# A sandwich of causal and windowed attention on one core: the loops of both main stages announce their jump back at the head of each iteration

**Profiler page.** How to read it: one execution, slowest core, us unless ns; L and a number is a source line. 1 busy time by engine, 2 the same in 40 slices (tenths; PEclk the granted TensorE clock), 3 DMA queues, 4 the chain that set the end, 5 groups by cost and what they waited for, 6 DMA issues and landing times. The chain is left out here.

```text
span 2320.0 us, 57840 instructions
## 1 busy us (share of the span) xinstructions
PE 2048.2 (88%) x20476; PEld 1354.5 (58%) x20476; DVE 1819.0 (78%) x3455; ACT 1634.9 (70%) x3312; POOL 1381.1 (60%) x2090
## 2 busy tenths in 40 slices
PE   2999999999999369999999999899999999999971
PEld 1555555555554256666666666566666666666641
DVE  2788788788786376988888888896898898798746
ACT  1676676676676266887787787786877787777745
POOL 3688787787786564655655655554564564564403
PEclk8999999999999579999999999999999999999985
DMA  1010000000000011010010010111011001001013
GB/s 35 2 28 16 16 24 19 16 18 26 15 15 20 28 48 32 18 34 18 18 34 18 18 34 18 28 34 31 18 25 28 19 20 32 18 18 34 18 37 110
DMA packets 50539, 60.13 MB, mean 26 GB/s; under 512 B 8144, under 2 KB 43392, under 8 KB 48256
## 3 DMA queue, kind: packets, MB, share of 16 engines
q1 hardware_dynamic: 50304, 56.58, 9.8%
HBM read 17.90 MB, written 8.39 MB: 11 GB/s over the span
## 5 line engine op out<-in xcount | busy, mean ns | idle before, releaser
L985 POOL TENSOR_TENSOR b_part_b<-b_raw,b_tabs 128x256 f32<-128x256 f32 x512 | 431.7, 874 | 345.6 <-ACT b_raw L1044 310.9
L994 POOL TENSOR_TENSOR b_qk<-b_qk,b_part_b 128x1024 f32<-128x1024 f32 x128 | 332.5, 2598 | 270.2 <-DVE b_qk L1144 263.0
L1144 DVE TENSOR_TENSOR b_qk<-b_raw,b_tabs 128x512 f32<-128x512 f32 x256 | 301.8, 1218 | 0.1
L1245 PE MATMUL b_work<-b_w_high,b_h_high 128*128 128x512 f32 x384 | 191.2, 498 | 31.0 <-DVE b_h_low L1134 19.2
L476 POOL TENSOR_SCALAR_AFFINE_SELECT a_probs<-a_probs 128x256 f32<-128x256 f32 x512 | 207.5, 418 | 0.0
L425 POOL TENSOR_TENSOR a_idle<-a_idle 128x1 f32<-128x1 f32 x432 | 84.7, 196 | 197.7 <-ACT a_probs L519 131.2
L1272 PE MATMUL b_work<-ident,b_qk 128*128 128x128 f32 x1024 | 162.1, 290 | 42.0 <-issue 32.0
L690 PE MATMUL a_work<-a_probs,a_v 128*32 128x512 f32 (+3 forms) x2048 | 182.2, 452 | 7.1 <-POOL a_probs L476 7.0
L1319 PEld LDWEIGHTS b_work<-b_v_even,b_pT 128*64 128x64 f32 x2048 | 140.8, 141 | 79.4 <-issue 76.7
L1272 PEld LDWEIGHTS b_work<-ident,b_qk 128*128 128x128 f32 x1024 | 127.1, 149 | 87.7 <-issue 65.1
L1065 ACT ACTIVATE b_probs<-b_sb,b_neg_max 128x128 f32<-128x128 f32 x512 | 147.9, 384 | 41.4 <-DVE b_neg_max L1166 41.0
(11 more groups left out here) (211 smaller groups left out, 5642.7 us busy)
## 6 DMA issues: line engine op xcount, KB each, us to landing
b_v_even<-b_v SPq DMA_DIRECT2D x32, 528.0 KB, 4.4
b_v_even<-b_v SPq DMA_DIRECT2D x32, 396.0 KB, 5.8
a_x_in<-in_L_attn_x SPq DMA_DIRECT2D x16, 256.0 KB, 3.5
a_x_again<-in_L_attn_x SPq DMA_DIRECT2D x16, 256.0 KB, 3.5
x_scratch<-a_x SPq DMA_DIRECT2D x16, 256.0 KB, 2.4
out<-c_y SPq DMA_DIRECT2D x4, 1024.0 KB, 5.4
b_w_raw<-in_L_ffn_wqkv SPq DMA_DIRECT2D x2, 768.0 KB, 4.3
b_tabs<-tab SPq DMA_DIRECT2D x2, 512.0 KB, 4.0
```

Of the source, the lines that this page charges most:

```text
L985: last = pool.tensor_tensor(part_b[:, x, :].rearrange("p (h d) -> p h d", d=DH)[:, :, lo:lo + DH // 2], raw[:, i % 2, x, :].rearrange("p ( ...
L994: pool.tensor_tensor(qk[:, i], qk[:, i], part_b[:], ALU.add).then_inc(c_made, 1)
L1144: last = dve.tensor_tensor(qk[:, i, x, :].rearrange("p (h d) -> p h d", d=DH), raw[:, i % 2, x, :].rearrange("p (h d) -> p h d", d=DH), ta ...
L1245: pe.matmul(x, h_high[:, t], w_high[:, cols], start=True, stop=False)
```

**Timings so far.**

- median of 3 runs: 2320.09 us
- the profiled execution: 2322.1 us
- its span, first to last instruction: 2320.0 us
- mean granted TensorE clock: 0.948
- TensorE matmuls busy: 2048.2 us (88%)
- DVE busy: 1819.0 us (78%)
- ACT busy: 1634.9 us (70%)
- POOL busy: 1381.1 us (60%)

**Computes.**

```python
x = x + layernorm(attn(layernorm(x)))     # 16 heads of 8, 4 groups of keys and values, rope, causal
x = x + layernorm(ffn(layernorm(x)))      # DEPTH = 2 layers
# attn: q, k, v = x @ W + b; scores = rope(q) @ rope(k).T / sqrt(8), causal mask; softmax(scores) @ v @ Wo + bo
# one layer of ffn:
h = shift_token(x)                        # the upper 64 features come from the token before
q, k, v = split(h @ wqkv)                 # 8 heads of 64
q, k = rotary_xpos(l2norm(q) * qs, l2norm(k) * ksc)
x = x + local_attention(q, k, v) @ wo     # windows of 64 tokens, each sees itself and the one before
h = layernorm(shift_token(x)) * lg + lb
a, g = split(h @ w1 + b1)
x = x + (a * gelu(g)) @ w2 + b2
```

**Change tried.**

`walk` no longer calls the loop of the engine but the one of the whole program, restricted to the same engine, and sets `hint_back_edge`. The loop's bounds, its step, its body and its engine are the same.

```diff
@@ -110,7 +110,7 @@
     for l in range(plan.depth):
         for b in range(3):
             step(l, b, b % 2)
-        with eng.Fori(3, B - 2, 2) as b:
+        with eng.bass.Fori(3, B - 2, 2, engines=[eng.engine], hint_back_edge=True) as b:
             step(l, b, 1)
             step(l, b + 1, 0)
         step(l, B - 1, 1)
```

**Estimate beforehand.** The prediction took TensorE, busy 88%, as the bound, stalling at 15 jumps back. From 2322.1 us profiled, minus 62.4 for the jumps plus 1.5 left over, it got 2261.2 us, hence a median of 2259 us, range 2254 to 2278 us.

**After the run.** Faster: a run takes 2.6% less time than it did.

The changed kernel takes 2261.18 us, the median of four runs (2259.34 to 2263.79), against 2321.53 us for the kernel before in the same comparison. The ratio is 0.9741, with a 95% interval of 0.9724 to 0.9757. The profiled execution took 2261.09 us, its span 2259.2 us against 2320.0 us.

What follows compares the result with a forecast made beforehand.

Runs made afterwards that it cites:

- the straight kernel: The kernel before with TensorE's three loops written out as straight code, other engines looping as before, no announcement; 2257.05 us, ratio 0.9732.
- e10_head_late: The changed kernel with TensorE's loop heads at the 233rd of a block's 256 instructions, body in nine blocks; 2368.99 us, ratio 1.0207 to the kernel before.

**What to carry to other kernels.**

Before tuning a loop, count the instructions of its body on each engine and look at the queue of code: if an iteration brings about as many packets as its body has blocks, the code isn't kept, and each jump may cost the engine that sets the pace what it cost here, 2.0 to 3.5 us of idle time and some clock. A step across the jump against the same step inside the body gives the price, and it can be had back by a shorter body, by straight code, or by an announcement, which works best where the body just fits and has to be read before the sequencer enters the body's last block. Where it doesn't fit, its worth depends on where head and branch lie in their blocks, and the exits have to be paid for.

**What the runs showed of the hardware.**

- TensorE keeps eight blocks of 256 instructions. A loop body stays in them up to seven blocks without an announced jump (884 pairs: 213 ns, 960 pairs: 3.7 us) and up to eight with one (1020 pairs: 233 ns, no packets; 1150 pairs: 0.4 us and nine packets a turn). DVE does the same with four blocks of 128 instructions (without an announcement 370 memsets: no stall, 400: 3.2 us; with one 480: no stall, 560: 1.2 to 1.4 us).
- A jump back whose target is there takes TensorE's sequencer 216 to 223 ns at the median (261 ns at most in the changed kernel), a branch that isn't taken 80 to 88 ns; with a fetch it is 3.3 to 3.9 us, of which the packet itself is about 1 us.
- Code that streams in without a jump costs nothing that a step shows: 165 packets in the straight kernel, steps of 41.8 us.
- A stall of 2.0 to 3.5 us on TensorE was followed by a stretch at the lower clock at 11 of 15 jumps of the kernel before: 3.4 us at ten of them, which costs 1.7 us, and 6.8 us at one. With two stalls close together (`e10_head_late`) it was 6.8 us and more behind 13 of 15.
